# Layer 1's queries and keys projected once per batch and spread into the head tiles by transfers inside SBUF

## The chip, the cores and the metric

The kernel runs on the 8 cores of one Trainium2 chip. Each core works on two of the sixteen batch elements, and no core waits for another. The metric is the device time of the slowest core in microseconds (us). Each core has TensorE (PE: matmuls, and PEld: its weight loads), VectorE (DVE), ScalarE (ACT), GpSimd (POOL), SyncE (SP, which here only issues transfers), SBUF with 128 partitions, and PSUM with 8 banks of 128 x 512 fp32.

## The reference

Two layers run one after the other on x of shape (16, 512, 128). Each does `x = x + s * g` on a layer norm of x, where s is attention and g a gate.

```python
# layer 1, cut
xn = _layernorm(x)
qkv = xn @ W_qkv + b_qkv                     # 128 -> 3 x 128
q, k, v = heads(q), heads(k), heads(v)       # 16 heads of 8
att = einsum('bhqd,bhkd->bhqk', q, k) / sqrt(8)
att = softmax(where(causal, att, -inf))
s = (att @ v) @ W_proj + b_proj
g = silu(ffn(xn))       # 128 -> 64, 64 x 16 relu units, -> 64 -> 128
x = x + s * g
```

Layer 0 has 16 heads of 64 with one shared key/value head of 64 and a null key, and a gated FFN of width 384. The weights of layer 1's attention are large (factor 8), so its scores are computed with more care than one fp32r product gives.

## The kernel before, in words

All activations lie transposed where they are multiplied: `x_lead` and `x_rest` (128 x 512) are the two parts of the normalised x, the value rounded to fp32r and what the rounding left. A product of two such pairs takes three matmuls (`three`, L997): lead by lead, rest by lead, lead by rest.

The program is a list of steps in one string, `ORDER` (L107). Every engine walks the same list and issues its own part of each step, in that order and strictly one after the other. A step's name is its kind, its indices, `@` the batch element (0 or 1), and after the colon the PSUM bank of each of its results. PE waits for a bank to be drained (`bankN_drained`) and the reader for it to be filled (`bankN_filled`). So the string sets both the order on each engine and which bank is reused when. The second batch element's layer 0 overlaps with the first one's layer 1.

Steps that matter here:

- `xt.1`: transposes the normalised x; ACT writes `x_lead`, DVE `x_rest`.
- `prep1.g` (g = 0 to 3): queries and keys of a group of four heads. On PE two times `three`, each with a weight of 128 columns: a head has 32 columns there, its 8 weight columns repeated three times and 8 columns of zeros. ACT (L602) rounds the part that is to be taken away, masked and biased, into one tile `cut1`; DVE (L827) adds the bias and subtracts it. The result is a tile `q1_st` or `k1_st` with 32 rows per head: for queries lead, rest, lead and a fourth block; for keys lead, lead, rest and a block of which the first row is -1. One 32-row matmul of these gives the product of all parts. ACT's k-part waits until DVE has used its q-part, as both use `cut1`.
- `sm.1.g.u` (u = 0, 1, 2): scores with queries in rows (PE L1122), then a row maximum on DVE (L852). For u = 0 DVE reads 128 x 512 for each of the four heads, for u = 1 384 and 128, for u = 2 256.
- `mt.1.g`: the maxima are transposed, copied by ACT and sent by SP (L424) into the fourth block of `q1_st`, so that the later scores come with the maximum subtracted.
- `st.1.g.u`: scores with keys in rows (PE L1168), exponentials on ACT (L647). `av1.g` multiplies with the values; `tr`, `att`, `proj` end the layer.
- `s1`, `ex`, `con`, `ffo`: layer 1's FFN; `v1` its values.
- `cut.1`: waits for the three FFN weight transfers (`ffn_loaded`), scales them on ACT (L552 to L554, three activations), and DVE then makes `wgu_rest` (L739).
- `kv.0`: layer 0's keys: a matmul, ACT's copy `k_lead`, DVE's two subtractions `k_rest` (L800, L801). `null` multiplies the null key through (L994), `max` takes the maxima of four heads (L869), `heat` and `warm` are matmuls without use of their result.

For the first batch element `q1_st` and `k1_st` hold two groups; the second's lie in the first four of the eight tiles of `q_two` and `q_max`.

## Time and profile before

| | |
|---|---|
| median of 3 runs | 322.01 us (320.59 to 325.9) |
| the profiled execution | 319.33 us; spans of its cores 313.7 to 317.6 us |
| PE busy | 288.1 us (91%), 1976 matmuls |
| DVE busy | 206.3 us (65%) |
| ACT busy | 182.3 us (57%) |
| POOL busy | 96.0 us (30%) |
| mean granted TensorE clock, both dies | 0.939 and 0.948 |

The profile is of core 6, the slowest. The times below are from the start of its span. A matmul's duration in the profile includes the time its columns take through the array, so that consecutive matmuls overlap; what one costs is the distance of starts.

### The profile page before, as it was taken

The numbers are of one execution on the slowest core, as the hardware profiler recorded it, in microseconds if no ns is written. First come the engines' busy times: TensorE is split into PE (matmuls) and PEld (weight loads), VectorE is DVE, ScalarE is ACT, GpSimd is POOL, SyncE is SP. The second block draws the span as 40 slices with busy tenths as digits, with TensorE's granted clock in tenths as the row PEclk, the third lists the DMA queues.
The fourth block names the chain that finished last, engine by engine and source line by source line (L and its number), as shares of the span: only waits on it lengthen the run. The fifth ranks groups of instructions, "written<-read, shape, count | busy, mean of one in ns | idle before, by whom it ended". The sixth has DMA issues, their size and how long they took to land. (4 is left out here: it accounts for less than half of the span.)

```text
span 317.6 us, 5830 instructions; the slowest of 8 cores (313.7 to 317.6 us)
## 1 busy us (share of the span) xinstructions
PE 288.1 (91%) x1976; PEld 182.6 (57%) x1976; DVE 206.3 (65%) x733; ACT 182.3 (57%) x364; POOL 96.0 (30%) x138
## 2 busy tenths in 40 slices
PE   6588899989999889999999999999798787898994
PEld 4267564735766467856566564786465433445463
DVE  2469879667104899476668834679547978966054
ACT  1262777755577162655865496540758574558940
POOL 5100085491939300483929385000200000000000
PEclk9657999999999999999999999999789798989998
DMA  7992622040022022040210000000000000000001
GB/s 161 284 286 90 183 86 67 4 133 2 1 68 66 0 71 66 0 135 2 80 55 0 3 4 0 0 3 2 0 3 2 0 1 4 0 4 0 3 3 66
DMA packets 8045, 15.40 MB, mean 48 GB/s; under 512 B 1232, under 2 KB 2256, under 8 KB 8016
## 3 DMA queue, kind: packets, MB, share of 16 engines
q1 hardware_dynamic: 7008, 12.26, 13.3%
q10 hardware_dynamic: 1008, 2.77, 3.0%
q8 instruction: 16, 0.26, 0.3%
q14 instruction: 13, 0.11, 0.1%
HBM read 5.98 MB, written 0.52 MB: 20 GB/s over the span
## 5 line engine op out<-in xcount | busy, mean ns | idle before, releaser
L852 DVE CUSTOM_DVE_ANT_0 bank<-bank,res 128x384 f32<-128x384 f32 (+3 forms) x256 | 117.9, 523 | 24.5 <-PE bank L1122 10.9
L634 ACT ACTIVATE probs<-bank 128x512 f32<-128x512 f32 (+1 forms) x96 | 45.9, 530 | 25.4 <-PE bank L1153 24.9
L647 ACT ACTIVATE probs<-bank 128x384 f32<-128x384 f32 (+1 forms) x96 | 42.2, 540 | 4.5 <-PE bank L1168 4.3
L1152 PE MATMUL bank<-q_two,k_lead 128*128 128x256 f32 (+2 forms) x128 | 43.4, 354 | 0.9 <-DVE rowmax L852 0.5
L473 POOL TENSOR_SCALAR_AFFINE_SELECT probs<-probs 128x256 f32<-128x256 f32 x64 | 24.2, 407 | 59.5 <-ACT probs L634 59.4
L1206 PE MATMUL bank<-probs,v 128*64 128x256 f32 (+3 forms) x256 | 39.3, 441 | 0.1
L1153 PE MATMUL bank<-q_max,k_rest 128*128 128x256 f32 (+2 forms) x128 | 39.3, 324 | 0.0
L534 ACT ACTIVATE o<-bank 128x512 f32<-128x512 f32 x24 | 14.5, 604 | 39.9 <-PE bank L1206 21.0
L487 POOL TENSOR_TENSOR key_sum<-key_sum,probs 128x512 f32<-128x512 f32 (+1 forms) x32 | 32.2, 1005 | 2.5
L1152 PEld LDWEIGHTS bank<-q_two,k_lead 128*128 128x128 f32 x128 | 24.0, 188 | 11.1 <-issue 5.8
L487 POOL TENSOR_TENSOR key_sum<-probs 128x768 f32<-128x768 f32 x16 | 29.3, 1831 | 1.7
L1206 PEld LDWEIGHTS bank<-probs,v 128*64 128x64 f32 x256 | 16.2, 136 | 21.6 <-issue 19.9
L1107 PE MATMUL bank<-k_lead,q_max 64*128 64x256 f32 (+2 forms) x128 | 23.9, 412 | 4.9 <-DVE rowmax L852 2.3
L852 DVE DVE_READ_ACCUMULATOR2_ANT rowmax<- 128x1 f32 x192 | 27.0, 141 | 0.1
L1153 PEld LDWEIGHTS bank<-q_max,k_rest 128*128 128x128 f32 x128 | 24.1, 189 | 1.2
L1107 PEld LDWEIGHTS bank<-k_lead,q_max 64*128 64x128 f32 x128 | 12.1, 199 | 16.8 <-issue 6.9
L534 ACT ACTIVATE q_two<-q_max 64x512 fp32r<-64x512 f32 x32 | 20.1, 629 | 0.7
L817 DVE TENSOR_TENSOR q_rest<-bank,q_max 128x512 fp32r<-128x512 f32 x16 | 11.0, 690 | 12.6 <-ACT q_max L534 12.6
L1260 PE MATMUL bank<-wout,o 128*128 128x128 f32 x128 | 18.1, 279 | 0.0
L1260 PEld LDWEIGHTS bank<-wout,o 128*128 128x128 f32 x128 | 16.4, 191 | 2.0 <-issue 0.9
L534 ACT ACTIVATE q_max<-bank 128x512 fp32r<-128x512 f32 (+1 forms) x20 | 10.6, 529 | 8.9 <-PE bank L1078 8.8
L690 ACT ACTIVATE o<-bank,res 128x512 f32<-128x512 f32 x16 | 12.2, 778 | 4.7 <-PE bank L1279 4.6
(182 smaller groups left out, 455.4 us busy)
## 6 DMA issues: line engine op xcount, KB each, us to landing
q_two<-q_rest SPq DMA_DIRECT2D x32, 128.0 KB, 2.4
q_max<-q_max SPq DMA_DIRECT2D x16, 256.0 KB, 2.4
probs<-stg_dram SPq DMA_DIRECT2D x3, 512.0 KB, 4.8
probs<-stg_dram ACTq DMA_DIRECT2D x2, 512.0 KB, 11.5
x_b<-x_dram SPq DMA_DIRECT2D x2, 256.0 KB, 10.0
res<-res_dram ACTq DMA_DIRECT2D x1, 512.0 KB, 7.3
wout<-wout_dram ACTq DMA_DIRECT2D x1, 512.0 KB, 15.5
out<-x_b SPq DMA_DIRECT2D x2, 256.0 KB, 2.0
```

The lines of the kernel that those rows point to most:

```text
L473: last = nc.gpsimd.affine_select(pr[:, j], pr[:, j], [[0, 2], [1, P]], ALU.is_ge, 0.0, base=0, channel_multiplier=-1)
L487: nc.gpsimd.tensor_tensor(total[:, :, 384 - wide:384], (pr[:, :, P:T] if n == 0 else total[:, :, 384 - wide:384]), pr[:, :, at:at + wide], ...
L534: return nc.scalar.activation(out, in_, ACT.Copy)
L634: nc.scalar.activation(probs0[:, h % GH, a:b], ps[:, 0:b - a], ACT.Exp, scale=float(D0) ** -0.5).then_inc(drained(stp), 1)
L647: nc.scalar.activation(probs1[i][:, j, a:b], ps[:, 0:b - a], ACT.Exp, scale=float(D1) ** -0.5).then_inc(drained(name), 1)
L690: nc.scalar.activation(pieces[i][:, n % GH, :], ps[:], ACT.Relu, scale=R("w1")[:, n:n + 1], bias=R("b1")[:, n:n + 1]).then_inc(drained(stp ...
L852: last = v.tensor_tensor_reduce(ps[:, at:at + w], ps[:, at:at + w], R("maskq")[:, T - w:T], 1.0, -3e38, ALU.add, ALU.max, (rowmax0, rowmax ...
L1107: last = mm(bank(name)[:, at:at + w], q_max[rows, slot(2 * p), P * qb:P * qb + P], k_lead[rows, 0:w], start=True, stop=True)
L1152: mm(ps[:, o], k_lead[:, ks], queries(q_two[:, slot(h)], qs), start=True, stop=False)
L1153: last = mm(ps[:, o], k_rest[:, h % 2, ks], queries(q_max[:, slot(h)], qs), start=False, stop=True)
L1206: last = mm(ps[D0 * c:D0 * c + D0, P * kb:T], v0[:, kb, :], pr, start=kb == 0, stop=kb == 2, skip_group_check=True)
L1260: last = mm(ps[:, c], o0[:, p, c], wout[:, p, :], start=p == 0 and n == 0, stop=False, skip_group_check=True)
```

## The change

The projection of layer 1 is made once for all heads: `prep1.0` alone is left of the four steps. Its weight has 128 columns for the 16 heads of 8, ordered so that column 32j + 4d + g belongs to group g, head j of it, element d. ACT writes the rounded value with bias to `qk1_lead`, DVE the rest to `qk1_rest`, q and k in tiles of their own (both lie in `o1`, which the FFN's `pieces` and the attention's outputs overwrite later; two ACT instructions wait for that). Then SP issues eight transfers inside SBUF per batch element: for queries and for keys one that fills every fourth partition from `fourth` (zeros, and -1 in some rows for keys) and three that copy lead or rest. A transfer's source has 128 partitions of 512 elements and its destination 32 partitions of 4 x 512. The score steps of a batch element wait for all eight (`q1_spread`). The -1 row lies at another place, so the transfer of maxima writes to other partitions. `q1_st` and `k1_st` of the first batch element now hold four groups. POOL makes `fourth` in the start (six small memsets in all). The weights' staging is smaller: 128 KB in place of 512 KB for `qk`; the causal mask is loaded with the bias rows. The order and the banks of nearly all steps are new.

```diff
-        qk_lead, qk_rest = sb("qk_lead", [P, 2, NG, P], F32R), sb("qk_rest", [P, 2, NG, P], F32R)
+        qk_lead, qk_rest = sb("qk_lead", [P, 2, P], F32R), sb("qk_rest", [P, 2, P], F32R)
...
+        fourth = sb("fourth", [P, 2, P], F32R)
...
-        q1_st = sb("q1_st", [P, 2, T], F32R), q_two[:, 0:NG]
-        k1_st = sb("k1_st", [P, 2, T], F32R), q_max[:, 0:NG]
-        cut1 = sb("cut1", [P, T], F32R)[:], q_two[:, NG]
+        q1_st = sb("q1_st", [P, NG, T], F32R), q_two[:, 0:NG]
+        k1_st = sb("k1_st", [P, NG, T], F32R), q_max[:, 0:NG]
...
+        qk1_lead, qk1_rest = [o[:, 0:2].bitcast(F32R) for o in o1], [o[:, 2:4].bitcast(F32R) for o in o1]
...
+                elif kind == "prep1":
+                    sp.wait_ge(fourth_made, 1 + GH)
+                    sp.wait_ge(drained("prep1", "k", 0), after(i, "prep1", "k", 0))
+                    sp.wait_ge(drained("prep1", "q", 0), after(i, "prep1", "q", 0))
+                    sp.sem_inc(passed, 1)
+                    for n, (dst, parts) in enumerate(((q1_st[i], (qk1_lead[i], qk1_rest[i], qk1_lead[i])), (k1_st[i], (qk1_lead[i], qk1_lead[i], qk1_rest[i])))):
+                        sp.dma_start(dst[3:P:4, :, :].bitcast(F32), fourth[:, n, :].unsqueeze(1).broadcast_to([P, NB, P]).bitcast(F32)).then_inc(q1_spread[i], 16)
+                        for r, src in enumerate(parts):
+                            sp.dma_start(dst[r:P:4, :, :].bitcast(F32), src[:, n, :].bitcast(F32)).then_inc(q1_spread[i], 16)
...
-                        sp.dma_start(q1_st[i][24:P:32, g % groups1[i], :].bitcast(F32),
+                        sp.dma_start(q1_st[i][3:P:32, g % groups1[i], :].bitcast(F32),
...
                 elif kind == "prep1":
-                    g = stp[1]
                     for n, which in enumerate("qk"):
-                        act.wait_ge(filled("prep1", which, g), nth(i, "prep1", which, g))
-                        ps = bank("prep1", which, g)
-
-                        if n == 1:
-                            act.wait_ge(drained("prep1", "q", g), after(i, "prep1", "q", g))
-                        elif g >= 1:
-                            act.wait_ge(drained("prep1", "k", g - 1), after(i, "prep1", "k", g - 1))
-                        nc.scalar.activation(cut1[i], ps[:], ACT.Identity,
-                                             scale=R("lowmask")[:, n:n + 1],
-                                             bias=R("bqk_low")[:, NG * n + g:NG * n + g + 1]).then_inc(lead_made[1], 1)
+                        name = ("prep1", which, 0)
+                        act.wait_ge(filled(name), nth(i, name))
+                        nc.scalar.activation(qk1_lead[i][:, n, :], bank(name)[:], ACT.Identity, bias=R("bqk")[:, n:n + 1]).then_inc(lead_made[1], 1)
...
                 elif kind == "sm":
                     g, u = stp[2:]
-                    for name in flow.distinct(i, stp + (0,), ("prep1", "k", g)):
-                        pe.wait_ge(drained(name), after(i, name))
+                    if g == 0 and u == 0:
+                        pe.wait_ge(q1_spread[i], 8 * 16)
```

The beginning of the order, its first words before and now:

```diff
-    ln.0@0 heat.12.0@0:1 nx.0@0 xt.0@0:3 heat.3.1@0:4 cut.0@0 kv@0:3 prep0.0@0:4 cut.4@0 sm.0.0.0@0:63 prep0.1@0:1
+    ln.0@0 heat.12.0@0:7 cut.0@0 nx.0@0 heat.3.1@0:6 xt.0@0:5 cut.4@0 cut.1@0 kv@0:2 prep0.0@0:6 qn@0:1 sm.0.0.0@0:06
```

On ACT in the start. Before, from layer 0's key copy `k_lead` to the three activations of `cut.1` (`probs<-o`, `wdown<-o`, `wgu_lead`):

```order
L534 ACTIVATE k_lead<-bank 128x512 [waits bank3_filled]
L534 ACTIVATE q_max<-bank 128x512 [waits bank4_filled]
L534 ACTIVATE q_two<-q_max 64x512 [waits lead0_made]
L534 ACTIVATE q_two<-q_max 64x512
L534 ACTIVATE q_max<-bank 128x512 [waits bank1_filled]
L534 ACTIVATE q_two<-q_max 64x512 [waits lead0_made]
L534 ACTIVATE q_two<-q_max 64x512
L534 ACTIVATE res<-bank 128x16 [waits bank0_filled,res0_loaded]
L552 ACTIVATE probs<-o 128x768 [waits ffn_loaded]
L553 ACTIVATE wdown<-o 128x384
L534 ACTIVATE wgu_lead<-probs 128x768 [waits ffn_scaled]
```

Now, from the first copies of the transposed x on:

```order
L551 ACTIVATE xf_b<-bank 128x512 [waits bank5_filled]
L551 ACTIVATE x_lead_b<-bank 128x512
L569 ACTIVATE probs<-o 128x768 [waits ffn_loaded]
L570 ACTIVATE wdown<-o 128x384
L551 ACTIVATE wgu_lead<-probs 128x768 [waits ffn_scaled]
L551 ACTIVATE k_lead<-bank 128x512 [waits bank2_filled]
L551 ACTIVATE q_max<-bank 128x512 [waits bank6_filled]
L551 ACTIVATE q_two<-q_max 64x512 [waits lead0_made]
```

`cut.1`, with its wait for the FFN weights' transfers, has moved from behind the two first query projections to ahead of `k_lead`, layer 0's key copy.

On PE, ahead of the second batch element's first layer-1 scores (`bank<-q_max,q_two 128x512`, the last row of each). Before, from within the first batch element's last `prep1` on, itself right behind the second's first:

```order
L1000 MATMUL bank<-x_lead_b,qk_rest 128x512
L1001 MATMUL bank<-x_rest_b,qk_lead 128x512
L999 MATMUL bank<-x_lead_b,qk_lead 128x512
L1000 MATMUL bank<-x_lead_b,qk_rest 128x512
L1001 MATMUL bank<-x_rest_b,qk_lead 128x512
L1310 MATMUL bank<-probs,v 32x512 x4
L1310 MATMUL bank<-probs,v 32x128 x4
L1310 MATMUL bank<-probs,v 32x384 x4
L1310 MATMUL bank<-probs,v 32x256 x4
L1006 MATMUL bank<-ident_b,maskk_b 128x128 x4
L1168 MATMUL bank<-q_st,k_st 128x512 x4
L1122 MATMUL bank<-q_max,q_two 128x512 x4
```

Now, from within `av1.1@0` on, which comes behind the second's only `prep1` and `s1` (`k_st,q_st 128x512` is `sm.1.3.0@0`, `spread` are `ex` steps):

```order
L1320 MATMUL bank<-probs,v 32x128 x4
L1132 MATMUL bank<-k_st,q_st 128x512 x4
L1320 MATMUL bank<-probs,v 32x384 x4
L1320 MATMUL bank<-probs,v 32x256 x4
L1289 MATMUL bank<-q_two,spread 128x512 x2
L1016 MATMUL bank<-ident_b,maskk_b 128x128 x4
L1178 MATMUL bank<-q_st,k_st 128x512 x4
L1279 MATMUL bank<-res,xf_b 128x128 x4
L1289 MATMUL bank<-q_two,spread 128x512
L1016 MATMUL bank<-ident_b,maskk_b 128x128 x4
L1178 MATMUL bank<-q_st,k_st 128x384 x4
L1132 MATMUL bank<-q_max,q_two 128x512 x4
```

The first batch element's last `prep1` is gone. The first `sm` step of its last group, three `ex` steps, `v1` (`res,xf_b 128x128`) and one more `st` step (`ident_b,maskk_b` and `q_st,k_st`) have moved ahead of the second's scores.

On SP, `prep1.0` of the second batch element (its destination tiles lie in `q_two` and `q_max`) and the next transfer of maxima:

```order
L418 DMA q_two<-fourth 32x16x128 [waits bank1_drained,fourth_made,bank7_drained]
L420 DMA q_two<-o 32x4x512 x3
L418 DMA q_max<-fourth 32x16x128
L420 DMA q_max<-o 32x4x512 x3
L436 DMA q_two<-q_max 4x4x128 [waits bank6_drained]
```

Nothing stood here before; the eight transfers (two from `fourth`, six from `o`, which holds lead and rest) go out one after the other, and the transfers of maxima that follow wait behind them.

## Rows read from the trace of the kernel before

**Rows 1.** Busy time by stretch: stretch, its length, engines (instructions), PEclk, DMA share, GB/s.

```profile
0.00:30.00 30.00, 22.43 (x85) 16.96 (x86) 17.06 (x56) 9.44 (x16) 5.28 (x13) 0.72 0.76 217
30.00:226.00 196.00, 187.23 (x1256) 121.77 (x1255) 130.95 (x450) 116.67 (x233) 90.74 (x125) 1.00 0.15 42
...
239.30:292.30 53.00, 44.97 (x345) 22.49 (x344) 42.93 (x172) 34.58 (x70) 0.00 (x0) 0.90 0.01 2
292.30:304.20 11.90, 11.74 (x140) 6.49 (x136) 1.59 (x7) 11.54 (x29) 0.00 (x0) 1.00 0.01 2
```

**Rows 2.** Timeline of ACT in the start: start us, us, instruction [idle before <-releaser].

```profile
14.05 0.60 ACT L534 ACTIVATE k_lead<-bank 128x512 fp32r<-128x512 f32 x1 [2.95 <-PE bank L1042]
...
22.11 0.84 ACT L552 ACTIVATE probs<-o 128x768 f32<-128x768 int32 x1
...
23.40 0.84 ACT L534 ACTIVATE wgu_lead<-probs 128x768 fp32r<-128x768 f32 x1
```

**Rows 3.** Line L389, the last of the FFN weight transfers: issue, and time to landing.

```profile
L389 SPq DMA_DIRECT2D o<-wd_dram x1: 1297/1297/1297, 3.4 to 3.4; - x1
...
DMA to landing us min/median/max: 14.9/14.9/14.9
```

**Rows 4.** Timeline of DVE in the start.

```profile
15.46 0.69 DVE L801 TENSOR_TENSOR k_rest<-bank,k_lead 64x512 fp32r<-64x512 f32 x1
...
18.67 0.70 DVE L852 CUSTOM_DVE_ANT_0 bank<-bank,res 128x512 f32<-128x512 f32 x1 [0.34 <-DVE wq_rest L724]
...
22.82 0.57 DVE L852 CUSTOM_DVE_ANT_0 bank<-bank,res 128x384 f32<-128x384 f32 x1 [2.20 <-PE bank L1107]
...
27.91 0.95 DVE L739 TENSOR_TENSOR wgu_rest<-probs,wgu_lead 128x768 fp32r<-128x768 f32 x1
...
30.46 0.18 DVE L869 TENSOR_TENSOR top<-s_null,rowmax 128x16 fp32r<-128x16 f32 x1
```

**Rows 5.** Timeline of PE, a `prep1` group's first matmul and what follows the group.

```profile
171.82 0.40 PE L999 MATMUL bank<-x_lead_b,qk_lead 128*128 128x512 f32 x1
...
173.21 1.02 PE L1273 MATMUL bank<-xf_b,res 128*128 128x512 f32 x2
```

**Rows 6.** Line L404, a copy of 128 x 512 inside SBUF: ns of an issue, us to landing.

```profile
L404 SPq DMA_DIRECT2D q_max<-q_max x16: 586/597/1076, 18.2 to 158.4; - x16
...
DMA to landing us min/median/max: 2.3/2.4/4.6
```

**Rows 7.** Busy time by stretch: three that show the DMA share or the clock.

```profile
155.00:160.00 5.00, 5.00 (x36) 2.33 (x33) 3.92 (x10) 3.76 (x9) 4.76 (x7) 1.00 0.65 184
225.00:230.00 5.00, 4.26 (x23) 3.04 (x24) 3.05 (x13) 3.18 (x8) 0.28 (x2) 0.59 0.00 0
...
265.00:270.00 5.00, 3.90 (x25) 1.39 (x26) 4.42 (x19) 1.44 (x4) 0.00 (x0) 0.69 0.01 3
```

**Rows 8.** Busy time of PE alone between `prep1.0@0` and `sm.1.0.0@0`.

```profile
161.26:170.05 8.79, 8.79 (x65) 1.00 0.00 0
```

**Rows 9.** Timeline of DVE, the second batch element: `prep1`, first scores, `v1`, last `prep1`, last scores.

```profile
235.34 0.75 DVE L827 SCALAR_TENSOR_TENSOR q_max<-bank,res,q_two 128x512 fp32r<-128x512 f32 x1 [0.91 <-ACT q_two L602]
...
239.28 0.70 DVE L852 CUSTOM_DVE_ANT_0 bank<-bank,res 128x512 f32<-128x512 f32 x1
...
244.23 0.87 DVE L929 TENSOR_TENSOR key_sum<-bank,res 128x128 f32<-128x128 f32 x4
...
279.45 0.75 DVE L827 SCALAR_TENSOR_TENSOR q_two<-bank,res,q_two 128x512 fp32r<-128x512 f32 x1 [1.71 <-ACT q_two L602]
...
291.72 0.47 DVE L852 CUSTOM_DVE_ANT_0 bank<-bank,res 128x256 f32<-128x256 f32 x1
```

**Rows 10.** Timeline of PE: the second batch element's first `prep1` begins.

```profile
231.20 0.78 PE L999 MATMUL bank<-x_lead_b,qk_lead 128*128 128x512 f32 x1
```

**Rows 11.** Line L602, ACT's part of `prep1` (ns min/median/max), and line L827 in one stretch.

```profile
L602 ACT ACTIVATE q_two<-bank,res x8: 777/778/780, 232.9 to 280.3; 128x512 fp32r<-128x512 f32 x8
...
239.30:292.30 53.00, 4.52 (x7) 0.90 0.01 2
```

More of the change, by code:

```diff
@@ new lines @@
+    prep0.1@0:3 vs@0:0 sm.0.1.0@0:42 sm.0.0.1@0:13 sm.0.1.1@0:04 null@0:5 sm.0.0.2@0:52 sm.0.1.2@0:60 max.0.0@0
+    gate.0@0:3 up.0@0:4 ln.0@1 mt.0.0@0:1 prep0.2@0:0 prep0.3@0:3 sm.0.2.0@0:75 st.0.0.0@0:1 sm.0.2.1@0:02
+    st.0.1.0@0:6 sm.0.3.0@0:34 st.0.0.1@0:7 st.0.1.1@0:6 st.0.2.0@0:0 st.0.0.2@0:5 sm.0.3.1@0:32 st.0.2.1@0:6
+    st.0.1.2@0:0 sm.0.2.2@0:75 st.0.3.0@0:3 sm.0.3.2@0:57 st.0.3.1@0:2 max.0.1@0 gate.1@0:1 st.0.2.2@0:6 up.1@0:7
+    prep0.4@0:3 mt.0.1@0:0 st.0.3.2@0:1 cut.3@0 sm.0.4.0@0:42 sm.0.4.1@0:65 av0.0.0@0:7 prep0.5@0:3 av0.1.0@0:0
@@ L351, in two_layers @@
         q_rows = [[sem(f"q_rows_b{i}g{g}") for g in range(NG)] for i in range(B)]
+        q1_spread = [sem(f"q1_spread_b{i}") for i in range(B)]
         q1_rows = [[sem(f"q1_rows_b{i}g{g}") for g in range(NG)] for i in range(B)]
@@ L455, in constants @@
                 nc.gpsimd.memset(v1[0], 0.0).then_inc(setup_g, 1)
+                nc.gpsimd.memset(fourth[:].bitcast(F32), 0.0).then_inc(fourth_made, 1)
+                pool.wait_ge(fourth_made, 1)
+                for j in range(GH):
+                    nc.gpsimd.memset(fourth[32 * j:32 * j + 4, 1, :].bitcast(F32), -1.0).then_inc(fourth_made, 1)
                 pool.wait_ge(setup_g, 6)
+                pool.wait_ge(fourth_made, 1 + GH)
                 nc.gpsimd.memset(ones[0], 1.0).then_inc(setup_g, 1)
@@ L685, in _ @@
                     ps = bank(stp)
+                    if n == 0 and i == 0:
+                        act.wait_ge(q1_spread[0], 8 * 16)
                     if n == GH:
@@ L699, in _ @@
                     g = stp[1]
+                    if g == 0 and i == 1:
+                        act.wait_ge(q1_spread[1], 8 * 16)
                     act.wait_ge(filled("av1", g), nth(i, "av1", g))
@@ L763, in _ @@
                     layer = stp[1]
+                    if layer == 1:
+                        dve.wait_ge(drained("out0"), after(i, "out0"))
                     for n in range(NB):
@@ L921, in _ @@
                                     ALU.add).then_inc(drained("out0"), 1)
-                    dve.wait_ge(drained("out0"), after(i, "out0"))
                 elif kind == "v1":
@@ L1365 @@
         onehot[:, g, g::4] = 1
-    lowmask = np.zeros((P, 2), f)
-    lowmask[part % 32 // D1 == 1, 0] = 1
-    lowmask[part % 32 // D1 == 2, 1] = 1
     sel = np.zeros((P, H // 2, P), f)
```

136 lines of the change are left out of this document (61 added, 75 removed).

## The prediction

> **What bounds the kernel now.** I read the busy times by stretch first, then the clock, then what each engine waited for. Four stretches have different limits [rows 1]. In the first 30 us everything waits for loads and for a chain through single instructions, and PE has a mean clock of 0.72 of 2.4 GHz, which is a mix of 1.2 and 2.4. From 30 to 226 us PE is busy 187.2 of 196.0 us at the full clock: PE is the bound, and a matmul taken out there shortens the time by what it costs. From 239.3 us to the end of the last row maximum at 292.2 us [rows 9] DVE works 42.9 of 53 us, PE 45.0 at a clock of 0.90 and ACT 34.6: DVE's row maxima are the chain there, and what keeps DVE idle counts too. After it ACT is full (11.5 of 11.9 us), then the tail. I leave the last two as they are: their work does not change.
>
> The sum is made against the profiled execution, 319.33 us (span 317.6), which is 2.7 us under the median of 322.01. I carry the difference over to the median.
>
> **Start: later.** `cut.1` now stands on ACT and DVE ahead of layer 0's keys. Its wait ends when the last FFN weight lands, 3.4 + 14.9 = 18.3 us [rows 3]. ACT's three activations took 22.11 to 24.24, 2.1 us [rows 2], so `k_lead` comes at 20.4 in place of 14.05: 6.4 us later. Not all of it is lost. The keys' rest on DVE, which ended at 16.15 [rows 4], then ends at 22.8 (0.95 for `wgu_rest`, 0.6 for ACT's copy, two of 0.69), and the first row maximum starts at about 23.7 in place of 18.67. From 18.67 to the maximum at 30.46 DVE had 2.20 of idle time and 0.95 for `wgu_rest`, both now behind it; what is left, 8.6 us, ends at 32.3, and 33.1 with the waits for the second query projection. PE, at the lower clock, adds up to 1 us. So `max` is 2.7 to 3.7 us late, and layer 0's first exponentials with it. One `sm` step that was done before the first `st` is now behind it, 0.5 us on PE. I take **+3.5 us**; bounds 0 (all absorbed) and 6.4 (none).
>
> **PE, 30 to 226 us.** Two groups of the first batch element fall into it. A group costs 173.21 − 171.82 = 1.4 us at the full clock [rows 5]. The second group's is the same length, so **−2.8 us**. What ACT and DVE save here (0.78 and 0.75 twice per group [rows 9, 11]) lies beside PE's work and counts nothing. POOL's six memsets fall where it idles.
>
> **The transfers, first batch element.** No transfer of this kind is in the trace. The nearest is the copy of 128 x 512 inside SBUF: 0.60 us to issue, 2.4 us from issue to landing [rows 6]. Eight of them, one behind the other: the last is issued after 7 x 0.60 = 4.2 us and lands at 6.6 us. By data they are 8 x 256 KB = 2.1 MB, and the queue moved 184 GB/s at a share of 0.65 [rows 7], so 283 GB/s at most: 7.4 us plus what a single copy needs beyond its data (2.4 − 0.9 = 1.5), 8.9 us. I take **8 us**. Bounds: 6.6, and 12.1 with the longest issue and the longest landing of that row, 7 x 1.08 + 4.6. The Trainium skill (DMA: Bandwidth & Descriptors, "Issuing engines are not separate DMA queues") says that the time a sequencer takes to initiate a DMA is usually small relative to the DMA itself. Here the row shows 0.60 us of 2.4, and eight issues are 4.8 us. By the page alone data would pace it and the spread would be the 8.9 us, by the row of the issue 6.6; the sum would change by 0.9 us one way and 1.4 the other at each place where it is exposed.
>
> From PE's last `prep1` matmul the chain is ACT 0.78, DVE 0.75 and gaps, 1.7 us, then the 8: 9.7 us. PE has work between: in the old trace 8.8 us lie between this `prep1` and the first scores [rows 8], and the new order has nearly the same amount there. So PE stalls **+1 us** (0 to 5).
>
> Up to the second batch element's `prep1.0`: +3.5 − 2.8 + 1 = +1.7.
>
> **The transfers, second batch element.** `prep1.0@1` started at 231.20 [rows 10] and takes to 233.4; with ACT and DVE to 235.2. Plus 8 us and 0.5 for the scores: DVE's first row maximum at 243.7 in place of 239.28 [rows 9], **+4.4**. In the meantime PE, ACT and DVE do what the order has put ahead.
>
> **DVE, to 292 us.** What no longer lies in its chain:
> - line L827: 4.5 us [rows 11];
> - idle time before L827, since k waited for q's tile and for ACT: 0.91 three times and 1.71 once [rows 9], 4.4 us;
> - moved ahead into the wait for the transfers: `sm.1.3.0@0`, four reads of 128 x 512 of 0.70 each less their overlap, 2.6 us, and `v1`, 0.9 us [rows 9].
>
> Together −12.4, with the late start −8.0. PE has less to do there: 18 matmuls less, 7 us of 45. That is no gain by itself, but the clock needs a word. It fell to 0.59 in 225 to 230, where PE was busy 4.3 of 5 us, and to 0.69 in 265 to 270, where it was busy 3.9 of 5 [rows 7]. The stall for the transfers and thinner work will bring one or two more such stretches, and a score step at 1.2 GHz reaches DVE later: **+1.5** (0 to 4). So **−6.5** for this stretch, and ACT, busy 34.6 of 53 and 4.7 us lighter, can follow.
>
> **Sum:** +1.7 − 6.5 = −4.8: the profiled execution about 314.5 us, the median **317.2 us**. With the bounds of start, transfers and clock that matter together, this case reaches from 312 to 321.5.
>
> **Rivals.**
> 1. **The start costs nothing.** DVE has idle time in the first 60 us, and `ln.0@1` (1.6 us of DVE) is moved into the start. Then PE catches up: 3.5 us less, 313.7. Against it: PE idled hardly 9 of 196 us from 30 on [rows 1], so little can be caught up. 0.17.
> 2. **Half of the gain on DVE stays away.** Idle time removed in front of L827 turns into waiting for PE's scores or for the transfer of the maxima, as ACT and PE are busy 65 and 85% there. Then 4 us more: 321.2. For it: DVE had 10.1 us of idle time in this stretch, and only 4.4 of them stood before L827. 0.23.
> 3. **The transfers are slow; slower than before.** Each microsecond over 8 is paid at both places, on PE at 170 us and on DVE at 240. At 10.4 us the gain is gone, at 13.6 us it is 2% slower; at half the rate (the destination has a quarter of the partitions, and `fourth` goes in pieces of 512 bytes), 2 x 7.4 + 1.5 = 16.3 us, it is 317.2 + 16.6 = 333.8. For it: nothing in the trace has this shape. Against: the queue has nothing else to move there, a DMA share of 0.01 [rows 1]. 0.09.
> 4. **The clock.** With less for PE to do it stays at 1.2 GHz for longer. PE's work of 239.3 to 292.3 is 45.0 x 0.90 = 40.5 us at the full clock, less 18 x 0.23 and 3 moved ahead: about 33. At a mean clock of 0.7 that is 47 us, more than DVE's 40.6; 5 us later, 321 or so after what I have already put in. It decides below a mean of 0.8. The Trainium skill (TensorE: Matmul & The Clock Gate, "Part 1: The HAM clock gate") says that the default state is throttled and that activity releases the throttle; by that rule fewer matmuls cost clock. The trace agrees in 225 to 230. 0.06.
>
> The forecast has 0.45.
>
> **Chances.** A measurement here can tell about 2%, 6.4 us, from no change: faster is below 315.6, slower above 328.4. Faster: a third of the forecast's case (0.15), nearly all of rival 1 (0.16), a little of 2: 0.33. Slower: half or more of rival 3, and some for a chain not foreseen in the new order: 0.08. Within: 0.59. The range takes in rivals 1, 2 and 4 and the low end of 3: 310.5 to 323.
>
> **What would show it.** Start: ACT's `k_lead` at about 20.4 us, `max` at 33 to 34, PE idle between about 19 and 22.8. The transfers: eight issues in 4.8 us, landing 8 us behind the first. PE's wait before the first L1132 of each batch element, 0 to 2 us for the first. DVE: line L838 four times, without idle time of 0.91 before the k-part, and the last row maximum about 5 us earlier than 292.2. It would be wrong if `k_lead` came on time, if the transfers took over 10 us, or if the clock from 240 to 290 fell below 0.8.

## The result and the profile after

The changed kernel takes **325.26 us** (median of 4 runs, 324.27 to 326.84) against 321.53 us (4 runs) for the kernel before beside it: ratio 1.013, 95% interval 1.007 to 1.019. It is slower, by less than 2%. The forecast was 317.2 us with a range of 310.5 to 323.0, so it missed in size and in sign. Some executions run in a slower state of the chip; the medians take in all executions, the ratios and their intervals leave those out.

The profiled execution took 326.84 us; its slowest core, 0, has a span of 325.1, the median core 321.9 (before: 317.0). Rows below are of core 1, whose span of 321.6 is near that median. First the page of the changed kernel (it is of core 0):

```profile
PE 292.5 (90%) x1942; PEld 182.3 (56%) x1942; DVE 195.9 (60%) x721; ACT 174.4 (54%) x352; POOL 97.2 (30%) x143
...
PEclk9755699999999999999999799999879676976999
...
L863 DVE CUSTOM_DVE_ANT_0 bank<-bank,res 128x128 f32<-128x128 f32 (+3 forms) x256 | 117.9, 521 | 44.6 <-PE bank L1132 27.9
```

34 matmuls and 12 DVE instructions fewer, yet PE is busy for longer. PEclk has six slices at 6 or 7 near the end (the page of the kernel before has two at 7 and none below), and the row maxima (L863) were kept waiting 44.6 us.

Busy time by stretch of the changed kernel, to be read against [rows 1] (stretch, its length, busy time of PE, PEld, DVE, ACT, POOL, PEclk, DMA share, GB/s):

```profile
0.00:30.00 30.00, 21.20 (x66) 15.82 (x67) 14.09 (x38) 8.94 (x15) 6.32 (x18) 0.69 0.68 189
30.00:226.00 196.00, 185.51 (x1237) 121.07 (x1239) 126.48 (x451) 111.40 (x221) 89.00 (x122) 0.99 0.19 55
...
240.00:300.00 60.00, 53.06 (x385) 24.62 (x386) 39.81 (x166) 34.87 (x75) 0.00 (x0) 0.77 0.11 37
290.00:300.00 10.00, 9.85 (x71) 5.67 (x74) 3.67 (x17) 8.55 (x21) 0.00 (x0) 0.66 0.00 1
```

and the last two stretches of the kernel before, core 1:

```profile
240.00:300.00 60.00, 53.63 (x428) 26.33 (x425) 40.52 (x164) 39.69 (x84) 0.00 (x0) 0.83 0.01 2
290.00:300.00 10.00, 9.81 (x113) 5.14 (x107) 2.33 (x9) 9.72 (x24) 0.00 (x0) 1.00 0.01 2
```

PE does fewer matmuls in 240 to 300 us and is busy as long, at a lower clock. Over all eight cores the clock there fell from 0.87 to 0.76. Busy time times clock, PE's work counted at the full clock, fell from 46.2 to 40.2 us, the busy time itself not at all (52.8 and 53.0). A fixed stretch holds different work in the two kernels, as the changed one is late. Taken from each kernel's own first to its own last row maximum of the second batch element, the mean clock fell from 0.86 to 0.73, and from there to the last exponential from 1.00 to 0.86.

The table follows the same points through every kernel that was run. Times of a point are medians over the eight cores of the profiled execution, from the start of each span: ACT's first exponential of layer 0; ACT's first instruction of `prep1.0@1`; DVE's first `sm.1.0.0@1`; the end of its last, `sm.1.3.2@1`; the end of the last exponential. The last column is the mean clock of 240 to 300 us over the cores.

| kernel | us, median | ratio to before [95%] | first exp. | `prep1.0@1` | first max. | last max. | last exp. | clock |
|---|---|---|---|---|---|---|---|---|
| before | 321.53 | | 34.5 | 230.4 | 236.8 | 291.6 | 303.5 | 0.87 |
| **changed** | 325.26 | 1.013 [1.007, 1.019] | 40.8 | 236.2 | 247.8 | 294.4 | 308.3 | 0.76 |
| e1 cut.1 later | 324.46 | 1.012 [1.007, 1.017] | 39.1 | 234.5 | 246.1 | 293.1 | 307.2 | 0.73 |
| e2 before, cut.1 earlier | 329.63 | 1.024 [1.016, 1.033] | 42.8 | 238.6 | 245.1 | 299.0 | 310.9 | 0.88 |
| e3 spread, old order | 326.90 | 1.017 [1.011, 1.022] | 35.1 | 230.5 | 242.3 | 296.9 | 309.4 | 0.73 |
| e4 two queues | 329.11 | 1.023 [1.015, 1.030] | 41.1 | 237.2 | 250.1 | 298.3 | 312.0 | 0.72 |
| e5 and constants ahead | 324.56 | 1.010 [1.007, 1.014] | 40.9 | 234.4 | 245.0 | 293.4 | 307.2 | 0.74 |
| e6 11 unused matmuls | 326.73 | 1.018 [1.014, 1.022] | 40.8 | 236.5 | 248.6 | 295.6 | 309.6 | 0.81 |
| e7 nothing to spread | 325.02 | 1.012 [1.008, 1.015] | 41.0 | 236.2 | 246.4 | 293.5 | 307.4 | 0.76 |
| e8 and half row maxima | 325.30 | 1.010 [1.004, 1.017] | 41.4 | 235.6 | 245.6 | 292.1 | 306.5 | 0.75 |
| e9 old start | 322.38 | 1.003 [1.000, 1.006] | 36.9 | 231.7 | 243.3 | 290.6 | 304.6 | 0.74 |
| **e10** old start, constants ahead | 318.92 | 0.994 [0.991, 0.997] | 36.2 | 230.0 | 240.0 | 287.7 | 302.0 | 0.74 |
| e11 18 unused matmuls | 326.44 | 1.014 [1.009, 1.019] | 40.7 | 235.7 | 247.6 | 295.6 | 309.2 | 0.83 |
| e12 no masks | 324.18 | 1.010 [1.007, 1.013] | 41.4 | 236.6 | 246.7 | 293.5 | 307.1 | 0.74 |
| e13 warm.3.3 back | 324.21 | 1.011 [1.008, 1.014] | 41.3 | 236.5 | 248.2 | 295.1 | 307.4 | 0.77 |
| **e14** e10 and warm.3.3 | 318.72 | 0.989 [0.985, 0.994] | 36.5 | 230.8 | 240.9 | 288.4 | 300.3 | 0.81 |
| e15 before, no warm.3.3 | 323.38 | 1.006 [1.002, 1.010] | 34.5 | 230.9 | 237.2 | 290.5 | 304.8 | 0.86 |

For the changed kernel its differences to the first row tell where the time went: +6.3 at the first exponential, +5.8 at `prep1.0@1`, +11.0 at the first row maximum, +2.8 at the last one, +4.8 at the last exponential, +4.9 at the end of the span.

### The profile page after: what moved, and what is told of

It is laid out like the page before. It is cut to its first block, busy times and chain, and to the rows that moved or that the text cites. A ratio compares the mean times of both kernels' runs of the same rounds, so it can differ in the third digit from the quotient of the medians.

```text
span 325.1 us, 5731 instructions; the slowest of 8 cores (319.0 to 325.1 us)
## 1 busy us (share of the span) xinstructions
PE 292.5 (90%) x1942; PEld 182.3 (56%) x1942; DVE 195.9 (60%) x721; ACT 174.4 (54%) x352; POOL 97.2 (30%) x143
## 4 chain that ended last, share of the span: by engine, by line
PE 58%; DVE 12%; ACT 10%; issue 6%; SPq 3%; DMA 3%; POOL 0%; DVEq 0%; ACTq 0%
PE bank L1216 10%; DVE bank L863 7%; PE bank L1162 5%; PE bank L1117 5%; ACT probs L656 5%; PE bank L1270 4%; PE bank L1163 4%; PE bank L1132 4%; PE bank L1320 2%; ACT probs L643 2%; PE bank L1178 2%; SPq L420 2%; PE bank L1200 2%; DVE rowmax L863 2%; PE bank L1232 2%
## 5 line engine op out<-in xcount | busy, mean ns | idle before, releaser
L863 DVE CUSTOM_DVE_ANT_0 bank<-bank,res 128x128 f32<-128x128 f32 (+3 forms) x256 | 117.9, 521 | 44.6 <-PE bank L1132 27.9
L1216 PE MATMUL bank<-probs,v 128*64 128x256 f32 (+3 forms) x256 | 41.5, 457 | 0.3 <-ACT probs L643 0.2
L1216 PEld LDWEIGHTS bank<-probs,v 128*64 128x64 f32 x256 | 17.0, 140 | 22.5 <-issue 20.9
L863 DVE DVE_READ_ACCUMULATOR2_ANT rowmax<- 128x1 f32 x192 | 26.7, 139 | 0.0
L1117 PEld LDWEIGHTS bank<-k_lead,q_max 64*128 64x128 f32 x128 | 12.1, 199 | 21.2 <-issue 7.9
```

Source lines behind the costliest of these rows:

```text
L863: last = v.tensor_tensor_reduce(ps[:, at:at + w], ps[:, at:at + w], R("maskq")[:, T - w:T], 1.0, -3e38, ALU.add, ALU.max, (rowmax0, rowmax ...
L1117: last = mm(bank(name)[:, at:at + w], q_max[rows, slot(2 * p), P * qb:P * qb + P], k_lead[rows, 0:w], start=True, stop=True)
L1216: last = mm(ps[D0 * c:D0 * c + D0, P * kb:T], v0[:, kb, :], pr, start=kb == 0, stop=kb == 2, skip_group_check=True)
```

## The start: cut.1 and the order around it

ACT of the changed kernel, core 1, in the start, to be read against [rows 2]; then DVE against [rows 4], and PE's null product:

```profile
17.51 0.84 ACT L569 ACTIVATE probs<-o 128x768 f32<-128x768 int32 x1 [5.14 <-DMA o<-wd_dram]
...
18.80 0.84 ACT L551 ACTIVATE wgu_lead<-probs 128x768 fp32r<-128x768 f32 x1
19.55 0.58 ACT L551 ACTIVATE k_lead<-bank 128x512 fp32r<-128x512 f32 x1
...
32.51 0.28 ACT L551 ACTIVATE null_out<-bank 128x128 f32<-128x128 f32 x1 [5.50 <-PE bank L1004]
```

```profile
22.98 0.70 DVE L863 CUSTOM_DVE_ANT_0 bank<-bank,res 128x512 f32<-128x512 f32 x1 [0.33 <-issue]
...
25.75 0.69 DVE L832 TENSOR_TENSOR q_rest<-bank,q_max 128x512 fp32r<-128x512 f32 x1 [1.30 <-ACT q_max L551]
...
33.41 0.43 DVE L863 CUSTOM_DVE_ANT_0 bank<-bank,res 128x256 f32<-128x256 f32 x1 [1.33 <-PE bank L1117]
...
35.09 0.17 DVE L880 TENSOR_TENSOR top<-s_null,rowmax 128x16 fp32r<-128x16 f32 x1
```

```profile
29.26 3.21 PE L1004 MATMUL bank<-wout,probs 128*128 128x128 f32 x16
```

ACT stood still for 5.14 us at the wait that the prediction named, and `k_lead` came at 19.55. From the first row maximum to `top` the prediction had counted 8.6 us; here it is 12.1, with DVE idle for 1.30 and 1.33 us in it and twice for 0.3. Between the two lies the null product, which the new order has ahead of `sm.0.0.2` and `sm.0.1.2` (the old one behind them): 3.2 us on PE at half the clock, and the matmuls whose maxima `top` needs stand behind it.

**e1**, the changed kernel with one step moved:

```diff
-    ... cut.4@0 cut.1@0 kv@0:2 ... sm.0.0.2@0:52 sm.0.1.2@0:60 ...
+    ... cut.4@0 kv@0:2 ... sm.0.0.2@0:52 cut.1@0 sm.0.1.2@0:60 ...
```

> The changed kernel with the step cut.1@0 alone moved back, from ahead of layer 0's keys to behind sm.0.0.2@0, where the kernel before had it. Theory A: the early wait for the FFN weights is what makes the start late; the first exponentials of layer 0 came at 40.8 us in place of 34.5 (median of the cores), and 3.3 of the 6.3 us were still there at the second batch's first row maximum (105.7 against 102.4). Then the first exponentials come at 35 to 36 here and the whole is 3 us faster than the changed kernel: about 322.3, ratio to the kernel before 1.00. Rival B: the start is late because of the rest of the new order there (null, gate and up ahead of mt.0.0) and the low clock; then the exponentials come at 38 or later and the whole gains under 1.5 us.

The first row maximum came 4.0 us earlier (18.9), the first exponential only 1.7, the last exponential 1.1, and the ratio hardly moved. Rival B holds here: with the new order around it, moving `cut.1` back gains little. That does not make the order the larger part, as e2 shows.

**e2**, the kernel before with the same wait put in:

```diff
-    ... cut.0@0 kv@0:3 prep0.0@0:4 cut.4@0 sm.0.0.0@0:63 ... sm.0.0.2@0:15 cut.1@0 sm.0.1.2@0:03 ...
+    ... cut.0@0 cut.1@0 kv@0:3 prep0.0@0:4 cut.4@0 sm.0.0.0@0:63 ... sm.0.0.2@0:15 sm.0.1.2@0:03 ...
```

> The kernel before with cut.1@0 alone moved ahead of layer 0's keys. Theory A: it costs about the same as in the changed kernel, +3 us at the end (324.5, ratio 1.009), with the first exponentials of layer 0 about 5 us later than 34.5. Rival B (the move is absorbed in 30 to 100 us, as PE has reserve there): ratio 1.000 to 1.004.

It costs 8.3 us at the first exponential, 8.2 at `prep1.0@1` and 7.4 at the end. Both theories had it too small. So `cut.1` alone, in the old order, makes the start later than the whole change did, and the two costs (this one and that of the new order) do not add up. By the medians of the cores `k_lead` comes 6.8 us late (19.8 against 13.0), and 1.5 us are added behind it. PE of e2, core 1, and then the stretch behind it, first of the kernel before and then of e2:

```profile
22.57 0.80 PE L1107 MATMUL bank<-k_lead,q_max 64*128 64x512 f32 x2 [7.56 <-DVE k_rest L801]
```

```profile
30.00:36.00 6.00, 5.31 (x21) 3.12 (x20) 5.17 (x12) 5.12 (x11) 0.00 (x0) 1.00 0.43 109
30.00:36.00 6.00, 5.12 (x26) 4.90 (x27) 5.18 (x26) 0.04 (x1) 0.00 (x0) 0.50 0.57 161
```

Behind a wait of 7.56 us PE kept the lower clock for longer: 0.50 from 18 to 36 us, where the kernel before has 0.50, 0.68 and 1.00 in three times 6 us and the changed one 0.50, 0.50 and 0.86. That this is the 1.5 us was not tried by itself. In the old order nothing in 200 us takes up a late start: PE is full there, and what comes late stays late.

**e9**, the changed kernel with the whole start of the kernel before:

```diff
-    ln.0@0 heat.12.0@0:7 cut.0@0 nx.0@0 ... null@0:5 sm.0.0.2@0:52 sm.0.1.2@0:60 max.0.0@0
-    gate.0@0:3 up.0@0:4 ln.0@1 mt.0.0@0:1 prep0.2@0:0 prep0.3@0:3 sm.0.2.0@0:75 st.0.0.0@0:1 ...
+    ln.0@0 heat.12.0@0:1 nx.0@0 ... sm.0.0.2@0:15 cut.1@0 sm.0.1.2@0:03 null@0:6 vs@0:5 max.0.0@0
+    gate.0@0:7 mt.0.0@0:6 prep0.2@0:3 sm.0.2.0@0:74 prep0.3@0:2 up.0@0:1 st.0.0.0@0:1 ln.0@1 ...
```

> The changed kernel with the steps up to the first st.0.0.0@0 in the order and the banks of the kernel before (cut.1 and null among them), and its own order from there. The first exponentials should come at 35 in place of 40.8. Theory H (a late start is never caught up: in the kernel before, cut.1 ahead made them 8.3 us late and the end 7.4): the whole comes 4 to 5 us earlier than the changed kernel, 320.5 to 321.5, ratio 1.00. Rival I (the new order recovers part of the start by itself, 3 of the 6.3 us by 102 us, so only 3 us are to be had): 322 to 323, ratio 1.004.

The first exponential comes at 36.9, the end 3.8 us earlier by the medians of the spans (318.1 against 321.9), the ratio is 1.003. That is between the two. The start therefore explains about three quarters of the loss of 4.9 us, though e9 still has its first exponential 2.4 us later than the kernel before.

## The transfers

The transfers of the changed kernel, core 1 (line L420, the six of eight that copy; ns of an issue min/median/max, first and last start), to be read against [rows 6]:

```profile
L420 SPq DMA_DIRECT2D q_two<-o x3: 586/602/617, 239.8 to 241.0; - x3
L420 SPq DMA_DIRECT2D q_max<-o x3: 654/667/767, 242.3 to 243.8; - x3
...
DMA to landing us min/median/max: 2.8/3.2/3.8
```

and the first matmul of `sm.1.0.0@1` behind them, and DVE's wait for it:

```profile
247.69 0.51 PE L1132 MATMUL bank<-q_max,q_two 32*128 32x512 f32 x4 [1.25 <-DMA q_max<-o]
```

```profile
248.38 0.70 DVE L863 CUSTOM_DVE_ANT_0 bank<-bank,res 128x512 f32<-128x512 f32 x1 [2.74 <-PE bank L1132]
```

From the first issue (239.05) to the landing that PE waits for (247.6) it is 8.6 us; 8 were predicted. PE itself waited only 1.25 us: it had other work of the order to do.

**e3** parts the transfers from the new order: the changed kernel with the old order and banks, less `prep1.1` to `prep1.3`.

```diff
-    ... av0.3.1@1 prep1.0@0:32 ... st.0.11.2@1:0 prep1.1@0:51 s1@0:3 ... prep1.2@0:03 ... (the order before)
+    ... av0.3.1@1 prep1.0@0:32 ... st.0.11.2@1:0 s1@0:3 ...
```

> The changed kernel (one projection, transfers inside SBUF) with the order and the banks of the kernel before, less the six steps prep1.1 to prep1.3. It parts the change of structure from the new order. Theory A (start, and the two waits for the transfers, are what costs; fewer matmuls help by 2.8 us at the full clock): start as before, -2.8 by 230 us, and the second batch's first row maximum 3 to 6 us later than before, since there is as little work ahead of it; then 8 us back on DVE: 316 to 320, ratio 0.985 to 0.995. Rival C (the transfers cost more than the projections saved, whatever the order): ratio 1.00 to 1.02, and the gain on DVE in 240 to 292 stays away for the lower clock.

Rival C holds. The start is the old one, and up to `prep1.0@1` nothing is gained (230.5 against 230.4, with a first exponential 0.6 late), though two groups of matmuls are gone. From 160 to 231 us PE is busy 65.4 us in place of 67.8 on core 1: the 2.4 us taken out turned into waits. Then the first row maximum is 5.5 us late and the last one 5.3: nothing on DVE came back. That the lower clock is the reason, as rival C says, this run does not show. What DVE waited for, core 1, 225 to 300 us (us in total, times, longest):

```profile
DVE bank L862 <- PE bank L1131: 17.9, 11, 8.7
```

and the stretch from 240 us, at a clock of 0.70:

```profile
240.00:300.00 60.00, 47.37 (x335) 22.11 (x336) 39.32 (x165) 28.98 (x63) 0.00 (x0) 0.70 0.03 10
```

So the new order is worth something: with the old start (e9) it takes the same structure from 1.017 to 1.003. With its own late start it is at 1.013, which the intervals do not part from 1.017.

**e4**: the four key transfers go from ACT's queue, SP keeps the four of the queries (the diff leaves out ACT's waits and the fourth one).

```diff
+                            for r, src in enumerate(parts):
+                                nc.scalar.dma_start(k1_st[b][r:P:4, :, :].bitcast(F32), src[:, 1, :].bitcast(F32)).then_inc(q1_spread[b], 16)
```

> The changed kernel with the four key transfers of each batch element issued by ACT (two ACT steps after prep1.0) beside SP's four. Theory A: the issues, 0.60 to 0.70 us each and one behind the other, pace the spread; the last issue comes 2.6 us earlier, and so does the second batch's first row maximum (245 in place of 247.8). If that wait is on the path the whole is 2 us faster (323). Rival F: after it the row maxima wait for PE or for other things anyway: the maximum comes earlier and the end does not, 325 +- 0.7.

Neither: the first row maximum came 2.3 us **later**. ACT of e4, core 1:

```profile
240.81 0.61 ACTq L578 DMA_DIRECT2D q_max<-fourth  x1
241.45 2.89 ACTq L580 DMA_DIRECT2D q_max<-o  x3
244.39 1.45 ACT L716 ACTIVATE o<-bank,res 128x512 f32<-128x512 f32 x2 [3.07 <-issue]
```

Four issues took ACT's queue 3.5 us, up to 1.0 us each, ACT stood idle for 3.07 of them, and its exponentials of `st.1.2.0@0` came 3.4 us later than in the changed kernel (246.5 against 243.1). The prediction had set the rule of the Trainium skill (DMA: Bandwidth & Descriptors, "Issuing engines are not separate DMA queues"), that starting a DMA takes little time beside the DMA itself, against the row. Here the trace disagrees with it: issues of 0.58 to 0.77 us stand beside 2.8 to 3.8 us to landing, eight in a row are over half of the 8.6 us, and on an engine with other work they cost that work.

**e5** adds to e4 that the two constant transfers (from `fourth`) are issued ahead of `prep1.0`.

```diff
+                    if (layer, g, i) in ((0, 2, 0), (1, 1, 0)):
+                        for n, dst in enumerate((q1_st[layer], k1_st[layer])):
+                            sp.dma_start(dst[3:P:4, :, :].bitcast(F32), fourth[:, n, :].unsqueeze(1).broadcast_to([P, NB, P]).bitcast(F32)).then_inc(q1_spread[layer], 16)
```

> As the kernel with two queues, and the transfers of the constant fourth rows, which depend on nothing of prep1, issued before prep1.0. Six transfers stay behind prep1.0, three per queue. Theory A: the last issue comes 3.2 us earlier than in the changed kernel, the first row maximum at 244.5, the whole 2.5 us faster (322.7). Rival F: 325 +- 0.7.

The first row maximum came at 245.0, as expected, 2.8 us earlier than in the changed kernel. But 1.8 of that was there at `prep1.0@1` already; the wait behind it shortened by 1.0, where 3.2 were expected. The last exponential came 1.1 earlier, and the ratio of 1.010 is 0.003 below, within the intervals.

**e7** takes the wait away altogether: the second element's eight transfers take their rows from the constant tile and are issued before `prep1.0@1`.

```diff
-                elif kind == "prep1":
+                elif kind == "prep1" and i == 0:
...
+                        if (i, g) == (0, 1):
+                            for dst in (q1_st[1], k1_st[1]):
+                                for r in (3, 0, 1, 2):
+                                    sp.dma_start(dst[r:P:4, :, :].bitcast(F32), fourth[:, 0, :].unsqueeze(1).broadcast_to([P, NB, P]).bitcast(F32)).then_inc(q1_spread[1], 16)
```

> The changed kernel in which the second batch element's eight transfers take their rows from the constant tile and are issued at mt.1.1@0, ahead of prep1.0@1, so that nothing waits for them behind it; its layer 1 scores are thus not those of the queries and keys. All other work is the same. Theory A: the first row maximum of the second batch comes about 9 us earlier (238 to 240 in place of 247.8), and with DVE free to go on the end comes 5 us or more earlier: 320 or less. Rival F (PE at the low clock is the bound from 240 to 292, whatever DVE does): the first maximum comes earlier, the last one by less than 2.5 us, 323 to 325.

Theory A falls. The first row maximum came only 1.4 us earlier, as PE, in order, still had its work ahead of it, and the last one 0.9. The wait for the transfers in itself is worth about 1 us of the end here.

## From 240 us: DVE, PE and the clock

**e8** is e7 with half the row maxima's columns for the second batch element (all scores are equal there).

```diff
+                            if layer == 1 and i == 1:
+                                w, at = w // 2, at + w // 2
```

> As the kernel with nothing to spread, and the second batch's layer 1 row maxima read half the columns (all scores are equal there). That takes some 10 us of the about 40 us that DVE works from 240 to 292 out. Theory A (DVE's row maxima are the chain there, as the prediction had it): 5 us or more faster than the kernel with nothing to spread. Rival F (PE is): under 2 us faster.

DVE works 28.6 us of 240 to 300 in place of 39.5 (medians of the cores), and the time is the same within the intervals (1.010 and 1.012); in the profiled executions the last exponential came 0.9 us earlier. DVE's waits for PE in that stretch, core 1, first of e7, then of e8:

```profile
DVE bank L867 <- PE bank L1136: 9.9, 13, 1.9
```

```profile
DVE bank L869 <- PE bank L1138: 19.2, 18, 2.5
```

Of the 11 us taken out 9.3 came back, on core 1, as waiting for PE. DVE's row maxima are not the chain.

**e12** is e7 without the 48 mask matmuls of the second element, so that its causal mask is left out.

```diff
-                        masked(bank(name), u)
+                        if i == 0:
+                            masked(bank(name), u)
```

> As the kernel with nothing to spread, and the 48 mask matmuls (128 columns each, in 12 of them twice) ahead of the second batch's layer 1 scores left out; about 4 us of PE's time at the clock it has there. Theory F (PE is the bound from 240 us, at its clock): 2 to 4 us faster than the kernel with nothing to spread (ratio 1.000 to 1.006 to the kernel before), unless the clock falls by as much. Theory G in its strong form (it does fall): ratio 1.010 to 1.014, mean clock of 240 to 300 us below 0.72. Theory A (DVE): no change, with the clock as it was.

PE's work at the full clock fell by 4.1 us (41.0 to 36.9), its busy time from 54.4 to 50.0, and the last exponential came 0.3 us earlier. The clock hardly fell (0.76 to 0.74). So PE alone is not the chain either. The stretch on core 1, first of e7, then of e12:

```profile
240.00:300.00 60.00, 54.14 (x401) 24.85 (x392) 39.36 (x166) 35.90 (x78) 0.00 (x0) 0.77 0.01 2
240.00:300.00 60.00, 49.70 (x377) 22.79 (x373) 40.48 (x167) 35.57 (x77) 0.00 (x0) 0.77 0.01 2
```

PE's waits, core 1, 240 to 300 us, add up to 9.4 us where they were 5.1 in e7; the longest of them in e12:

```profile
PE bank L1183 <- DVE key_sum L867: 1.7, 2, 1.0
PE bank L1183 <- ACT probs L660: 1.5, 2, 1.3
PE bank L1183 <- DVE rowmax L867: 1.5, 2, 0.9
```

Relieving one engine turned its time into waiting for another, both times. My reading is that the turn of the engines through eight banks in one fixed order sets this stretch, each step at PE's clock of the moment; that reading was argued from e8 and e12, not tried by itself. Nor was a run made that relieves ACT, or DVE and PE together, or that shortens the way of the maxima through SP.

**e6** and **e11** give PE work without use, to see whether the clock follows: 11 matmuls of 512 columns in three places, and 18 in about the places of the old projections.

```diff
+    warm.6.90@1:7 sm.1.0.0@1 ... warm.2.91@1:3 ex.3@1 ... warm.3.92@1:4 sm.1.2.0@1 (e6)
+    warm.6.70@1:7 sm.1.0.0@1 ... warm.6.71@1:0 sm.1.1.0@1 ... warm.6.72@1:4 st.1.1.1@1 (e11)
```

> The changed kernel with 11 matmuls more whose result is not used (6 ahead of sm.1.0.0@1, where PE waits for the transfers, 2 ahead of ex.3@1, 3 ahead of sm.1.2.0@1), to keep PE busy in front of the stretches in which its clock was 1.2 GHz (mean clock 0.70 to 0.77 from 255 to 300 us against 0.90 and 1.00 before). Theory D: the clock is what took the gain on DVE; with a clock of 0.85 or more from 250 to 300 the last row maximum comes 3 to 4 us earlier and the whole is 3 us faster than the changed kernel, about 322. Rival E: DVE and the late start of the second batch's scores set this stretch, and PE's clock does not matter or does not rise: no gain, up to 1 us lost (325 to 326.5).

> The changed kernel with 18 matmuls of 128 rows and 512 columns, results unused, about where the kernel before had its projections of the second batch (6 ahead of each of sm.1.0.0@1, sm.1.1.0@1 and st.1.1.1@1). At the full clock they are 18 x 0.21 = 3.8 us of PE. Theory G (PE is the bound from 240 us and its clock falls when such work is taken away, so that removing it saved nothing): the mean clock of 240 to 300 us rises from 0.77 to 0.83 or so and the end stays within 1 us of the changed kernel's. Rival J (the clock does not follow; PE's work simply adds): clock below 0.79 and 3 to 5 us slower, 328 to 330.

e11, core 1:

```profile
240.00:300.00 60.00, 53.33 (x382) 26.44 (x381) 38.65 (x164) 34.62 (x75) 0.00 (x0) 0.83 0.09 31
```

Theory G holds for e11 in its main point: the clock rose from 0.76 to 0.83, and 3.8 us of matmuls moved the last exponential by 0.9 us and the ratio from 1.013 to 1.014. PE was busy for no longer on core 1 (53.33 us against 53.06): the higher clock took up the added work. Read the other way round, taking such matmuls out would gain next to nothing, since the rest then runs at a lower clock. I take this for a part of what the change did; the removal itself was not tried apart from the transfers. In e6 the clock rose to 0.81 and the time by 1.5 us; Theory D, that the clock could be bought back with a profit there, falls.

**e13 to e15** are about the last piece. From the last row maximum to the last exponential the changed kernel lost another 2.0 us (+2.8 to +4.8), at a mean clock over the cores of 0.86 against 1.00. The old order has three unused matmuls, `warm.3.3@0`, just ahead of the last row maxima, which the new one lacks.

```diff
-    ... st.1.2.1@1:4531 st.1.3.0@0:2760 ...
+    ... st.1.2.1@1:4531 warm.3.3@0:2 st.1.3.0@0:2760 ... (e13, and e14 on e10; e15 takes it out of the kernel before)
```

> The changed kernel with the three unused matmuls of warm.3.3@0 put back ahead of st.1.3.0@0. Theory K (they hold the clock after 290 us): the mean clock of 290 to 300 us rises from 0.68 to 0.9 or more and the end comes 1.5 us earlier, 323.5. Rival L (the clock there depends on what went before over a longer time): clock below 0.8, 325 to 326.

> The kernel with the old start and the constant rows sent ahead, and warm.3.3@0 ahead of st.1.3.0@0. Its mean clock of 290 to 300 us was 0.88 already. Theory K: up to 1 us faster than without, ratio to the kernel before 0.990 to 0.993. Rival L: 0.6 us of matmuls for nothing, 0.994 to 0.997.

> The kernel before without the three unused matmuls of warm.3.3@0. Theory K: its mean clock of 290 to 300 us falls from 1.00 to 0.8 or less and it is 1 to 2 us slower, ratio 1.003 to 1.006. Rival L: clock unchanged, ratio 0.998 to 1.000.

290 to 300 us on core 1 of e13, e14 and e15:

```profile
290.00:300.00 10.00, 9.07 (x88) 5.00 (x84) 5.67 (x27) 9.19 (x23) 0.00 (x0) 1.00 0.01 2
```

```profile
290.00:300.00 10.00, 9.85 (x121) 4.86 (x120) 0.69 (x1) 9.72 (x25) 0.00 (x0) 1.00 0.01 2
```

```profile
290.00:300.00 10.00, 9.88 (x93) 5.72 (x97) 2.33 (x9) 8.84 (x22) 0.00 (x0) 0.83 0.01 2
```

All three went Theory K's way, e13 with 1.1 us in place of 1.5. Means over the cores in that stretch: 0.88 with the matmuls put back (e13), 1.00 in e14, 0.80 without them in e15. From the last row maximum to the last exponential (median over the cores of each core's own distance) it takes 11.9 us before, 13.7 in the changed kernel, 11.9 in e13, 14.2 in e10, 11.9 in e14 and 13.6 in e15; e2 and e3, which have the matmuls, take 11.9 too. So in this stretch the three are worth 1.7 to 2.3 us. They are not free: they stand ahead of the last row maxima, which come 0.7 us later in e13 and in e14 than without them. What is left at the last exponential is 0.9 us in e13, 1.7 in e14 and, the other way, 1.3 in e15. Of the ratios only e15's interval (1.002 to 1.010) shows it by itself; e13's overlaps that of the changed kernel and e14's that of e10.

**e10** puts together what had helped: e9's order, and e5's constant transfers ahead with all issues on SP (both diffs stand above). SP's issues behind `prep1.0@1`, core 1:

```profile
233.58 1.82 SPq L418 DMA_DIRECT2D q_two<-o  x3
235.44 1.88 SPq L418 DMA_DIRECT2D q_max<-o  x3
```

> As the kernel with the old start, and the four transfers of the constant rows issued ahead, all by SP: six transfers stay behind each prep1.0, and the second batch's first row maximum comes 1.3 us earlier. Theory H with the wait for the transfers on the path at half its size: 0.5 to 1 us faster than the kernel with the old start, ratio 0.998 to 1.000, the best so far. Rival F (PE at its low clock is the bound from 240 us): no difference to the kernel with the old start.

It is faster than the kernel before: 0.994 [0.991, 0.997]. It gained 3.5 us on e9 by the medians (2.6 by the spans of the profiled executions) where 0.5 to 1 was expected. Two issues fewer are 1.3 us; it was already 0.7 ahead at the first exponential, where the two kernels do the same, and 1.7 at `prep1.0@1`. Why the rest comes is open. With `warm.3.3` (e14) it is 0.989 [0.985, 0.994], the best kernel of this study.

## Why the prediction was wrong, step by step

The steps can be added up against the measured points (profiled executions, +4.9 us at the end where −4.8 was forecast):

| step | predicted | measured |
|---|---|---|
| start | +3.5 | +6.3 |
| from there to `prep1.0@1` | −1.8 | −0.5 |
| to the first row maximum | +4.4 | +5.2 |
| to the last row maximum | −10.9 (−12.4 and +1.5) | −8.2 |
| to the end | 0 | +2.1 |

The differences are 2.8, 1.3, 0.8, 2.7 and 2.1 us, all the same way: no single step makes up the 9.7 us between forecast and measurement. The start and the tail are nearly the whole loss against the kernel before (3.8 us come back in e9, 0.9 in e13; no run has these two alone), and that no gain stands against them is the part of PE and DVE in the middle.

- **Start.** `k_lead` late (6.5 us by the medians of the cores for 6.4), PE idle behind it, and the place of the wait were right, and the first row maximum was 5.3 late for 5.0. The term was mis-sized behind that, +6.3 where 3.5 was taken: the working took 3.2 us of DVE's idle time and `wgu_rest` off the way to `top`, but DVE idled as long again there, 1.33 us of it behind the null product, and `top` was 6.5 us late for 2.7 to 3.7. Nor is 6.4 the bound for "none absorbed": e2 has 8.3. That a late start stays late, e2 shows; rival 1 (0.17) is refuted.
- **PE, 30 to 226 us.** −2.8 us was taken as the gain of two groups on a full engine. This step failed: in the old order (e3) the sum of it and the stall was −0.5 from the first exponential to `prep1.0@1`, where −1.8 was forecast. PE was full by the mean over 196 us, but what was taken out of it from 160 to 231 turned into waits. The changed kernel has −0.5 too; which places of its order lose it was not tried.
- **Transfers.** Nearly the right size: 8.6 us for 8, and on core 1 PE stood 0.6 us for the first batch element's (1 was taken) and 1.25 for the second's. Rival 3 is refuted. An issue took up to 0.77 us where 0.60 was reckoned, eight of them 5.5 us for 4.8. The exposure was 0.8 us larger. On core 1 it is 3.9 us from PE's first matmul of `prep1.0@1` to the first issue (4.0 was reckoned), 8.6 to the landing and 0.7 to DVE (0.5), 13.2 in place of 12.5.
- **DVE, to 292 us.** This is the step that failed in kind. 12.4 us were taken off DVE as if it were the chain. e3 gained none of it, and e8, with 11 us less for DVE, 0.9 at most. In the changed kernel 8.2 us came back between the first and the last row maximum, but PE starts 290 matmuls between these two points where the kernel before starts 343 (medians of the cores): 18 of the 53 are the removed projections and 3 are `warm.3.3`; the others the order has put elsewhere, those listed with the change ahead of the late scores. Rival 2 had the sign right (waits take the place of the idle time) with a half; it was more.
- **The clock.** Named, priced at +1.5, and as rival 4 given 0.06. The clock did fall as rival 4 said: its mean from 240 to 290 us was 0.77, below the 0.8 from which it was to decide, and its time of 321, like rival 2's 321.2, was the nearest to the outcome. But that PE at this clock is then the chain is not borne out: e12 took 4.1 us of PE's work out and gained 0.3, and e6 and e11 raised the clock to 0.81 and 0.83 and gained nothing. How much of the miss is the clock's stays open. The working also put the 18 matmuls at 7 us of PE's time in one place and at 18 x 0.23 = 4.1 in another; by [rows 5] three groups are 4.2, and the sum used neither. e11 shows the clock following the matmuls, 0.76 to 0.83. The Trainium skill (TensorE: Matmul & The Clock Gate, "Part 1: The HAM clock gate") says that activity is what releases the throttle; e11, e13 and e15 agree with it.
- **The tail.** "I leave the last two as they are: their work does not change." The way from the last row maximum to the last exponential took 2.0 us more, at a clock of 0.86 in place of 1.00: `warm.3.3` was gone. The removed step stood in the old order and was not priced at all. Put back (e13) it restores this stretch, less the 0.7 us that it costs ahead of it.

With the start and the tail alone at their measured size the forecast would have been 322.1 (317.2 + 2.8 + 2.1), still 3.2 us under the 325.26 that was measured.

## What to carry to other kernels

A gain on the engine that looks like the chain is real only if the others could run ahead of it: before counting it, ask what that engine would wait for next, and test by halving its work. Matmuls taken out of a stretch in which PE's clock already swings between its two levels can be worth less than their time (here 0.3 us for 4.1 in e12), and unused matmuls standing in an order may be holding the clock for what follows, so each one that a change drops is a term of the sum. A delay in the start of a list that every engine walks in order goes through to the end where PE is full behind it.
